# Moving the feed-forward part of a three-part decoder layer into one instruction stream with its last cross-attention

**Trace summary.** How to read it: one execution, slowest core, us unless ns; L and a number is a source line. 1 busy time by engine, 2 the same in 40 slices (tenths; PEclk the granted TensorE clock), 3 DMA queues, 4 the chain that set the end, 5 groups by cost and what they waited for, 6 DMA issues and landing times. The chain is left out here.

```text
span 2650.0 us, 37955 instructions
## 1 busy us (share of the span) xinstructions
PE 2494.3 (94%) x13656; PEld 2133.0 (80%) x13656; DVE 1776.5 (67%) x3581; ACT 1462.2 (55%) x3196; POOL 594.9 (22%) x439
## 2 busy tenths in 40 slices
PE   7899999999999999999999999999999999548997
PEld 5788878888888888888888888888888888436775
DVE  3566655656777765556877755567777666558887
ACT  3655565665666665555666655556666555353221
POOL 0111122221112131211122222111121100246564
PEclk8999999999999999999999999999999999868999
DMA  5344443543432345333322443343233332312331
GB/s 202 112 157 153 157 163 133 189 149 119 135 100 84 102 158 179 108 101 121 100 79 99 155 165 120 107 128 101 79 98 116 120 123 87 145 66 70 111 103 72
DMA packets 165957, 322.38 MB, mean 122 GB/s; under 512 B 19984, under 2 KB 78096, under 8 KB 162832
## 3 DMA queue, kind: packets, MB, share of 16 engines
q1 hardware_dynamic: 165776, 320.00, 36.5%
HBM read 250.74 MB, written 69.21 MB: 121 GB/s over the span
## 5 line engine op out<-in xcount | busy, mean ns | idle before, releaser
L614 PE MATMUL ps<-wvo,outT 128*128 128x512 f32 x3072 | 741.6, 395 | 3.9 <-DVE cq L974 2.3
L614 PEld LDWEIGHTS ps<-wvo,outT 128*128 128x128 f32 x3072 | 566.4, 188 | 129.8 <-issue 11.8
L753 ACT ACTIVATE prob<-ps,nmax 128x512 f32<-128x512 f32 (+3 forms) x512 | 267.6, 525 | 341.6 <-DVE nmax L950 336.5
L994 DVE TENSOR_TENSOR y<-ps,y 128x512 f32<-128x512 f32 x512 | 330.8, 680 | 76.7 <-PE ps L614 74.0
L528 PE MATMUL ps<-cq,wabs 128*128 128x512 f32 x1152 | 301.0, 406 | 4.8 <-DVE wabs L922 4.8
L1200 POOL TENSOR_TENSOR r_turn<-r_turn,sin 128x512 f32<-128x512 f32 x64 | 82.8, 1293 | 964.2 <-ACT r_turn L738 964.2
L760 ACT ACTIVATE prob<-prob,rinv 128x512 f32<-128x512 f32 (+3 forms) x512 | 246.1, 552 | 63.5 <-DVE rinv L1111 63.5
L628 PEld LDWEIGHTS ps<-pT,kv 128*128 128x128 f32 x1536 | 245.4, 188 | 38.7 <-ACT k_turn L791 4.9
L628 PE MATMUL ps<-pT,kv 128*128 128x512 f32 (+3 forms) x1536 | 262.7, 320 | 10.0 <-DVE y L994 4.1
L950 DVE TENSOR_REDUCE nmax<-ps 128x1 f32<-128x512 f32 (+3 forms) x512 | 251.6, 491 | 17.4
L528 PEld LDWEIGHTS ps<-cq,wabs 128*128 128x128 f32 x1152 | 209.7, 191 | 44.7 <-DVE wabs L922 5.2
(11 more groups left out here) (177 smaller groups left out, 4563.4 us busy)
## 6 DMA issues: line engine op xcount, KB each, us to landing
wvo<-keep_o SPq DMA_DIRECT2D x192, 512.0 KB, 5.1
wabs<-keep_q SPq DMA_DIRECT2D x288, 192.0 KB, 2.5
keep_o<-wvo SPq DMA_DIRECT2D x64, 512.0 KB, 5.3
wv_raw<-wvp SPq DMA_DIRECT2D x16, 1152.0 KB, 6.7
keep_q<-wabs SPq DMA_DIRECT2D x96, 192.0 KB, 2.7
pw_raw<-wdm SPq DMA_DIRECT2D x30, 512.0 KB, 4.8
wq_raw<-wqp SPq DMA_DIRECT2D x32, 256.0 KB, 2.7
y<-x SPq DMA_DIRECT2D x4, 2048.0 KB, 12.8
```

Of the source, the lines that this page charges most:

```text
L614: last = nc.tensor.matmul(dst, outT[oi][:, p % 2, hh, P * i:P * i + P], wvo[wi][:, hh, SEQ * g:SEQ * g + SEQ], start=(hh == 0 and c == 0), ...
L753: nc.scalar.activation(prob[:, PCOL[i]:PCOL[i] + P * (i + 1)], ps[:, bk, c0:c0 + P * (i + 1)], ACT.Exp, bias=nmax[:, i:i + 1], accum_out=r ...
L994: nc.vector.tensor_tensor(dst, full(name), dst, ALU.add).then_inc(drained[bank_of(name)], 1)
```

**Timings so far.**

| | us |
|---|---|
| median of three executions (lowest, highest) | 2653.14 (2651.86, 2654.89) |
| the profiled execution's own time | 2651.68 |
| its span in the profile | 2650.0 |

**Reference program.**

```python
x = _layernorm(x + _L0_attn_ref(x, ...))                 # 32 heads, latent attention, causal
x = _layernorm(x + _L0_xattn_ref(x, ctx_1024, ...))      # 32 heads, 64 keys a batch
x = _layernorm(x + _L0_ffn_ref(x, ...))

def _dynamic_quant(x, inv_smooth):
    xs = x.astype(jnp.float32) * inv_smooth
    scale = jnp.maximum(jnp.max(jnp.abs(xs), axis=-1, keepdims=True) / QMAX, 1e-08)
    return (jnp.clip(jnp.round(xs / scale), -QMAX, QMAX), scale)

def _quant_gemm(q, x_scale, w_q, w_scale):
    return (q @ w_q.T) * x_scale * w_scale[None, :]

def _L0_ffn_ref(x, ...):                                 # 1024 -> 512 (gate, up) -> 1024
    x_flat = x.reshape(-1, H).astype(jnp.bfloat16)
    qg, sg = _dynamic_quant(x_flat, inv_gate)
    qu, su = _dynamic_quant(x_flat, inv_up)
    inter = jax.nn.silu(_quant_gemm(qg, sg, w_gate, s_wgate)) * _quant_gemm(qu, su, w_up, s_wup)
    inter = jnp.clip(inter, -10.0, 10.0).astype(jnp.bfloat16)
    qi, si = _dynamic_quant(inter, inv_inter)
    return _quant_gemm(qi, si, w_down, s_wdown)
```

**Modification.** The second block and its loop are gone. The feed-forward part is unrolled into the same `step(n)`: tile t has its stages at step N + 2t plus an offset (two half steps a tile), from loading the rows at -5 to the store at +8, so it runs beside the last heads (its start) and the last cross-attention. Turned tiles take banks of the ring that attention uses; products use banks 0 to 2. The weights are cut in 24 pieces of 128x512; each is loaded into room that attention no longer needs, multiplied by its column scales on GpSimd, copied to its high part on ScalarE and split on VectorE, the gate's pieces at steps N-11 to N-4, the up pieces at N-1 and N, the down pieces at N+1 and N+2. Rounding of the gate and up rows and the last norm's application are on ScalarE; the scale of the gate rows is applied inside the Silu; the up product is scaled and gated in one VectorE operation; the residual is added together with the down product's scale on VectorE. `x2` and `rx` have one buffer each. The diff, cut (lines removed with the second block are shown by their heads only):

```diff
@@ -64,10 +64,33 @@
+LOAD_X, CAST, SCALE_G, SCALE_U = -5, -4, -3, -2
+TURN_G, TURN_U, GATE, UP, SCALE_I, TURN_I, OUTER, SUM, CENTRE, STORE = -1, 0, 0, 1, 2, 3, 4, 6, 7, 8
+FFN_END = N + 2 * (NB - 1) + STORE
+PIECES = 24
+FETCH_STEP = (N - HEADS + 1, N - 2, N)
+SCALE_STEP = [N - 11 + i for i in range(8)] + [N - 1] * 4 + [N] * 4 + [N + 1] * 4 + [N + 2] * 4
+SPLIT_STEP = SCALE_STEP[:16] + [N + 2] * 8
 SBANK = {3: (0, 0), 2: (1, 0), 1: (2, P), 0: (2, 0)}
...
+def tile_at(n, after):
+    t, odd = divmod(n - N - after, 2)
+    return t if not odd and 0 <= t < NB else None
...
-    for stage in ("xo", 0, 1, "xs", 2, 3, "xT", "xv", "xp"):
-        if stage in X_STAGES:
+    for stage in ("xo", 0, 1, "turns", "xs", 2, 3, "ti", "xT", "xv", "xp"):
+        if stage == "turns":
+            t = tile_at(n, TURN_U)
+            if t is not None:
+                out += [("tu", t, k) for k in range(2)]
+            t = tile_at(n, TURN_G)
+            if t is not None:
+                out += [("tg", t, k) for k in range(2)]
+        elif stage == "ti":
+            t = tile_at(n, TURN_I)
+            if t is not None:
+                out.append(("ti", t))
+        elif stage in X_STAGES:
             u = unit_at(l, stage)
             if b >= 1 and u is not None:
...
-        ffn_raw_at = px_at - 3 * 4 * KX * FF
-        assert work <= ffn_raw_at
-        w3_raw = [sb(f"w3_raw{i}", [P, KX * FF], F32, at=ffn_raw_at + 4 * KX * FF * i) for i in range(3)]
-        place["at"] = tail_base + 3 * 4 * KX * FF
-        bc_g, bc_u = sb("bc_g", [P, DM], F32), sb("bc_u", [P, DM], F32)
-        bc_i, bc_sg, bc_su = (sb(n, [P, FF], F32) for n in ("bc_i", "bc_sg", "bc_su"))
...
+        low_at = (rooms(("cq0", 0, 3), ("kvT0", 0, 1), ("kvT1", 0, 1), ("kr0", 0, 1), ("kr1", 0, 1), ("kv0", 0, 1))
+                  + rooms(("cq0", 3, 3), ("cq1", 3, 3), ("wabs0", 0, 2))
+                  + rooms(("prob", 0, 2), ("pT0", 0, 2), ("pT1", 0, 2), ("kv0", 1, 1), ("kv1", 1, 1)))
+        high_at = (rooms(("cq1", 0, 3), ("kv1", 0, 1), ("pw_hi0", 0, 2), ("pw_hi1", 0, 2))
+                   + rooms(("wabs1", 0, 2), ("cos", 0, 1), ("sin", 0, 1), ("r_turn", 0, 1), ("r_sum", 0, 1), ("kvT0", 1, 1), ("kvT1", 1, 1))
+                   + rooms(("wvo0", 0, 4), ("wvo1", 0, 4)))
+        w_raw3 = [sb(f"w3_raw{i}", [P, FF], F32, at=low_at[i]) for i in range(PIECES)]
+        w3 = [[sb(f"w3_hi{i}", [P, FF], F32R, at=high_at[i]) for i in range(PIECES)],
+              [sb(f"w3_lo{i}", [P, FF], F32R, at=low_at[i]) for i in range(PIECES)]]
         ps = ctx.enter_context(nc.psum_tensor("ps", [P, 8, SEQ], F32))
...
                             sp.wait_ge(x2_st, 16 * SB * b)
                             sp.dma_start(y[:, (b + 1) % 2], x[b + 1]).then_inc(s_y[(b + 1) % 2], 16)
-                    if n == N + 3:
-                        filled_by(("o", N - 1, SB - 1))
-                        for i, w_in in enumerate((wg_in, wu_in, wd_in)):
-                            sp.dma_start(w3_raw[i][:], w_in).then_inc(w3_ld, 16)
-                        sp.wait_ge(x2_st, 16 * SB * (BATCHES - 1))
-                        for dst, src in ((bc_g, inv_g), (bc_u, inv_u), (bc_sg, s_g), (bc_su, s_u), (bc_i, inv_i)):
-                            sp.dma_start(dst[:], src.partition_broadcast(P)).then_inc(bc_ld, 16)
+                    for g, (src, scales) in enumerate(((wg_in, s_g), (wu_in, s_u), (wd_in, s_d))):
+                        if n == FETCH_STEP[g]:
+                            if g == 0:
+                                filled_by(("av", N - HEADS - 1))
+                                filled_by(("pj", BATCHES - 1, 1, M_ORDER[-1]))
+                                for dst, row in ((bc_g, inv_g), (bc_u, inv_u), (bc_i, inv_i)):
+                                    sp.dma_start(dst[:], row.partition_broadcast(P)).then_inc(bc_ld, 16)
+                            elif g == 1:
+                                filled_by(("q", N - 1))
+                            else:
+                                filled_by(("av", N - 1))
+                            sp.dma_start(bc_s[g][:], scales.partition_broadcast(P)).then_inc(bs_ld[g], 16)
+                            for k in range(8):
+                                sp.dma_start(w_raw3[8 * g + k][:], src[:, FF * k:FF * k + FF]).then_inc(w3_ld[g], 16)
+                    t = tile_at(n, LOAD_X)
+                    if t is not None:
+                        if t:
+                            sp.wait_ge(f_xb, t)
+                        sp.wait_ge(x2_st, 16 * max(t + 1, SB * (BATCHES - 1)))
+                        sp.dma_start(x2[:], x2_dram[t]).then_inc(x2_ld, 16)
+                    t = tile_at(n, OUTER)
+                    if t is not None:
+                        if t:
+                            sp.wait_ge(f_o, t)
+                        else:
+                            filled_by(("o", N - 1, SB - 1))
+                        sp.dma_start(rx[:], x2_dram[t]).then_inc(rx_ld, 16)
+                    t = tile_at(n, STORE)
+                    if t is not None:
+                        sp.wait_ge(l_out, t + 1)
+                        sp.dma_start(out[t], o[:, t % 2, :]).then_inc(out_st[t % 2], 16)
                 for n in STEPS:
                     step(n)
                 sp.wait_ge(x2_st, 16 * NB)
...
+                def times(dst, rows, pieces):
+                    for k, piece in enumerate(pieces):
+                        for i in range(2):
+                            last = nc.tensor.matmul(dst, rows[:, k, :], w3[i][piece][:], start=(k == 0 and i == 0),
+                                                    stop=(k == len(pieces) - 1 and i == 1))
+                    return last
+                def gate(t):
+                    settled(("tg", t, 0))
+                    settled(("tg", t, 1))
+                    if t:
+                        pe.wait_ge(f_ub, t)
+                    else:
+                        pe.wait_ge(w_lo, 8)
+                        pe.wait_ge(exp_done, SB * N)
+                    times(ps[:, 0, :], qgT, range(0, 8)).then_inc(f_gate, 1)
+                def up(t):
+                    settled(("tu", t, 0))
+                    settled(("tu", t, 1))
+                    pe.wait_ge(f_sil, t + 1)
+                    if t == 0:
+                        pe.wait_ge(w_lo, 16)
+                    times(ps[:, 0, :], quT, range(8, 16)).then_inc(f_up, 1)
+                def down(t):
+                    settled(("ti", t))
+                    if t:
+                        pe.wait_ge(f_o, t)
+                    else:
+                        pe.wait_ge(w_lo, 24)
+                    times(ps[:, 1, :], qiT, range(16, 24, 2))
+                    times(ps[:, 2, :], qiT, range(17, 24, 2)).then_inc(f_down, 1)
...
                     cross("xo", turn_cross_values)
                     if out:
                         outputs(n - 2, (0, 1))
+                    ffn(TURN_U, turn_up_rows)
+                    ffn(TURN_G, turn_gate_rows)
                     cross("xs", cross_scores)
                     if out:
                         outputs(n - 2, (2, 3))
+                    ffn(GATE, gate)
+                    ffn(UP, up)
+                    ffn(TURN_I, turn_inner)
                     cross("xT", turn_rows)
                     cross("xv", cross_values)
+                    ffn(OUTER, down)
                     cross("xp", turn_cross_probs)
                     if 0 <= n < N:
...
+                def whole(dst, name):
+                    nc.scalar.activation(dst, full(name).rearrange("p (a b) -> p a b", a=4), ACT.Copy,
+                                         bias=-MAGIC).then_inc(drained[bank_of(name)], 1)
+                def rounded(src, rec, s_rec, done, t):
+                    act.wait_ge(s_rec, 3 * t + 3)
+                    if t == 0:
+                        act.wait_ge(f_magic, 1)
+                    nc.scalar.activation(src, src, ACT.Identity, bias=magic[:], scale=rec[:]).then_inc(done, 1)
+                def feed_forward(n):
+                    t = tile_at(n, SCALE_G + 1)
+                    if t is not None:
+                        rounded(qg[:], rg, f_ag, f_qg, t)
+                    t = tile_at(n, SCALE_U + 1)
+                    if t is not None:
+                        rounded(qu[:], ru, f_au, f_qu, t)
+                    t = tile_at(n, TURN_U)
+                    if t is not None:
+                        for k in range(2):
+                            whole(quT[:, 4 * k:4 * k + 4, :], ("tu", t, k))
+                    t = tile_at(n, TURN_G)
+                    if t is not None:
+                        for k in range(2):
+                            whole(qgT[:, 4 * k:4 * k + 4, :], ("tg", t, k))
+                    t = tile_at(n, GATE)
+                    if t is not None:
+                        act.wait_ge(f_gate, t + 1)
+                        if t:
+                            act.wait_ge(f_ib, t)
```

(218 more changed lines are left out.)

231 lines of the change are left out of this document (23 added, 208 removed).

**Forecast.** Behind the heads, TensorE's summed work was to bound the kernel: 285 us, less 14 for the clock, is 271. Then 2262 + 271 + 17 + 20 = 2570 of span, about 2572 us device time, between 2548 and 2612.

**Outcome.** Faster: a run takes 2.6% less time than it did.

The changed kernel takes 2583.18 us (median of four, 2580.62 to 2586.41) against 2653.1: a ratio of 0.9736, 95% interval 0.9722 to 0.9749, 69.9 us less. Its profiled execution took 2586.41 us with a span of 2584.6, so the spans differ by 65.4 only.

The account below looks back on a forecast made before the run.

Parts of the forecast that it names:

- the overlap: After the last head: sixteen tiles fill TensorE's gaps in the last cross-attention, 106 us with 58 us of TensorE work.
- Cheaper tiles: Feed-forward tiles: 15.5 us each, set by VectorE's work and handoffs; with roundings and scalings moved, VectorE has about 10 us.
- TensorE's sum: Behind the last head: TensorE's work sets the end, 58 + 6 + 218 + 3 = 285 us, 271 after the clock's return.
- The heads: Last heads: TensorE has no gap; weights are readied there, with slowing by splits only part of an estimated 20 us.
- The clock: Last cross-attention: its TensorE work shrinks from 58 us to 44 when the clock stays up, returning some 14 us.
- the stalls: Mixed steps: in-order engines stall; an estimated 20 us, which also covers weight splits slowing the last heads.
- the last tile's chain: End of the kernel: rounding, down product, statistics and store behind the last tile's second product add 17 us.
- The rival that it named: Half steps with cross-attention stay ruled by handoffs across five engines' queues, 21 at 13 us; span 2678; slower 0.03.

**Why the prediction was right on the gain, and where it missed.**

The prediction said 2572 us, in a range of 2548 to 2612; the kernel took 2583.2. The gain was 69.9 us where 81 were forecast.

**Main cause: the overlap, right.** The claim was that sixteen tiles would fill the gaps of the last cross-attention, a chain of handoffs in which TensorE was busy 58 of 106 us. With the feed-forward part moved back behind the cross-attention, and nothing else undone, the kernel took 2615.6 us: the overlap alone is worth 32.4 us, nearly half of the gain and the largest part of it. With the roundings on VectorE in both kernels it is worth 35.6 (2633.2 less 2597.6). In the profiles it is idle time that went: behind 2264 us TensorE was idle 77.5 us with the cross-attention apart and 49.4 with the overlap (the spans end at 2614.5 and 2584.6), while its busy time was nearly the same, 273.0 and 271.1.

**Cheaper tiles, right in direction, the reason incomplete.** The prediction held that a tile's 15.5 us were VectorE's work and handoffs, and that TensorE's sum would rule once two roundings, which it read as 1.5 and 1.7 us (the rows have 1.48 and 1.64), left VectorE. In the tiles of the kernel before (2396 to 2636 us) TensorE did wait for VectorE, 19.0 of its 22.3 idle us for two roundings, that of the up rows, which moved, and that of the inner rows, which did not:

```profile
PE ps L1315 <- DVE qu L1410: 10.2, 10, 1.1
PE ps L1315 <- DVE qi L1410: 8.8, 13, 2.8
```

In the changed kernel a tile takes 13.2 us with TensorE busy 77.5 of 78. With the roundings put back on VectorE the kernel took 14.4 us more, and 17.6 more where the cross-attention ran apart. But VectorE was then busy only 76% of the time. A rounding there takes 0.75 us alone and 2.4 when GpSimd's multiplication is already running. This stood in the trace of the kernel before: of its sixteen roundings of the up rows fourteen began with GpSimd at work and took 1.5 us or more, and the other two took 0.75. On ScalarE all 32 roundings take 1.22 to 1.25 us. So what left VectorE was 3.1 us a tile, of which about half was a wait. When VectorE's order was changed so that this rounding no longer fell beside GpSimd, 9.0 of the 17.6 us came back (2624.2), with every operation still on its engine. That run changed the order and removed the collision at once, so how the 17.6 us split between order, collision and VectorE's load is not shown. The Trainium skill, SBUF — State Buffer, "Who interferes with whom", says that `tensor_scalar` can enter VectorE's two-port modes, and that in these VectorE and GpSimd contend for one pair of ports, which the instruction issued first keeps to its end. The trace agrees that the rounding waits for GpSimd's instruction; it ended 0.56 us behind it, where its own 0.75 us behind the end would be 0.19 later (the profile's times on GpSimd are rough).

**The remainder: early weights, one stream and the smaller savings.** With the feed-forward part behind the cross-attention and the roundings on VectorE, the kernel still took 20.0 us less than before. The two traces split the 18.9 us between their spans: the first Silu starts 13.2 us earlier (2386.0 against 2399.2; no weight is split behind the last cross-attention, no block ends; 1.9 of the 13.2 were there at the end of the heads), fifteen tiles then take 214.3 us instead of 224.4, which is 10.1, and 4.4 go back in the drain (30.8 us behind the last Silu against 26.4). No run takes these changes apart: whether the 10.1 us come from the scalings merged on VectorE or from weights that are ready is not shown. The sum of the three parts is 20.0 + 17.6 + 32.4 = 70.0.

**The heads, right.** Nothing was taken for 24 weight pieces in the last heads but part of a margin of 20 us. The 128th head's values are ready 3.4 us later than before in the profile, and 2.4 of these were there from the 25th head on, long ahead of any part of the change; in the traces of the experiments that offset was -1.7 to +0.4. From the 25th head to the 128th the changed kernel lost 1.0 us. The four kernels with the tiles 22 steps later, which prepare the gate and up pieces in the same heads, lost -0.2 to +0.1, so the pieces cost nothing that shows; the two others with tiles beside the last heads lost 0.8 and 1.7.

**The clock: the size came out, by luck in part.** The prediction had 14 us of TensorE time return, all from the cross-attention's own products, as the clock stays up (58 us to 44). TensorE's busy time behind 2264 us fell from 283.1 us to 271.1, and the sum had 271. But with the cross-attention apart again, at a clock of 0.74, it was 273.0: 10.1 of the 12.0 us had gone without any overlap. They are the feed-forward part's: behind 2368 us TensorE was busy 227.1 us in the kernel before and 216.6 with the feed-forward part kept apart, for nearly the same number of matmuls (1088 and 1093). Why they shrank is not shown. The cross-attention's five stages did shrink, from 58.7 us before and 59.9 apart to 51.3 in the mixed steps, where the granted clock was 0.91; the 7.4 us less than before are half of the forecast 14. But the tiles' own matmuls, which have 1.00 where tiles run alone and 0.91 in the mixed steps, took 234.7 us in the changed kernel and 228.4 with the cross-attention apart: most of the 8.6 us went back. So the overlap removed idle time and hardly any busy time.

**The step that failed: the stalls, mis-sized.** The prediction allowed 20 us for stalls and 17 for the last tile's chain. The mixed steps had 33.9 us of TensorE idle time; the drain had 15.0. With 0.5 between them that is 12 us too little in all, and it is the miss: the drain was mis-sized by 2, the stalls by 14. What those 34 us are: the largest waits are in cross-attention stages. Turning its rows waited 7.9 us for the normed rows. Three stages waited 15.0 us for banks of the ring, the five PSUM banks that attention's and the tiles' stages take in turn: 7.0 us the scores, for banks that VectorE's scaling of the values frees, 6.5 and 1.5 the turned probabilities and the values, for banks that ScalarE had not yet drained of a tile's turned gate rows. The first normed rows came at 2296 instead of 2270. Their statistics on VectorE began only at 2293, behind the four splits of the keys, which took 4.5 us while GpSimd scaled the last weight pieces. Table loads are not the reason: ScalarE loads a table when it changes between Silu and Exp, thirteen loads of 1.28 us sit in these steps, and with Silu replaced by Identity, which removes all of them, the kernel took 2581.9 us and TensorE's idle time there stayed at 33.3. For the burst of eight down-weight pieces (their scaling and splitting in two steps) there is only a run with the feed-forward part apart: spread over later steps, the burst's 5.1 us at the start of the cross-attention came back, and the kernel took 2615.2 us as against 2615.6. What the burst costs in the mixed steps was not tested. How the 34 us split between the order of VectorE's queue, that of ScalarE's and the five-bank ring was not settled; neither an order nor the number of banks was changed in the mixed steps.

**The rival that it named, no.** A tile takes two half steps. Thirteen microseconds a half step in the mixed steps would have made the span 2678. They took about 9.5 (200 us for 21 half steps), and 6.6 behind them.

**What to carry to other kernels.**

A stage that leaves TensorE idle half the time in chains of handoffs is worth filling with independent work: count the gain as the idle time that the other work can enter (here 28 us went), and allow for mixed steps more idle time than either stage's own waits suggest, here 16% of TensorE's time. Do not add the clock's return in full: the filled stage's products shrink, but the work that fills it ran at a lower clock (0.91) than alone (1.00), and here only 1.9 us of busy time were left as gain. Before moving an operation off a busy engine, look at its shortest instance in the trace: where equal shapes differ by a factor of three, part of the time may be a wait for something shared, and another place in the queue can give back a part of it without another engine (here 9.0 of 17.6 us). Weight preparation that is moved to another step still takes its time on three queues there; here, spread over steps that were chains themselves, it cost the same (2615.2 us and 2615.6).

**What the hardware showed that was not expected.**

Some VectorE operations from SBUF to SBUF stretch when GpSimd is at work. Beside the rounding above (0.75 against 2.38 us), here are the four splits of the cross-attention's keys, 32x256 each (minimum, median, maximum in ns), in the kernel before and in the changed kernel with its feed-forward part 22 steps later, where GpSimd scales weight pieces at that time:

```profile
L1067 DVE TENSOR_TENSOR kb<-kc_raw,kb x4: 402/416/422, 2265.9 to 2267.2; 32x256 fp32r<-32x256 f32 x4
```

```profile
L1290 DVE TENSOR_TENSOR kb<-kc_raw,kb x4: 874/1394/1532, 2268.8 to 2272.7; 32x256 fp32r<-32x256 f32 x4
```

An operation of 0.42 us took 1.39, about the length of one piece on GpSimd (1.3 to 1.4 us). These are subtractions of two SBUF tiles; the section of the Trainium skill named above has such instructions contend with a GpSimd instruction that reads SBUF, and these rows agree. Not every operation stretched. The down product's evictions read PSUM: in the same kernel 26 of them began while a GpSimd instruction of over 0.5 us ran and took 741 to 752 ns, and four met none and took 742 to 751. Nor did the maxima over 128x1024 masked scores, from SBUF to SBUF, in the kernel before: 1.22 us, four beside GpSimd and four not.
